# Placing steps cut into nine column ranges, with the selected bit in PSUM

## The diff under test

A placing step works on nine ranges of columns (eight of 484 and one of 480) instead of the whole width. For two ranges at a time the selected bit goes to banks 4 and 5 of PSUM; the product of bit and place goes to `moved`, and the places whose bit is set are cleared by a comparison of the bit with 0 times the place, instead of by subtracting `moved`. The addition of the moved entries goes by the same nine ranges, all of it in SBUF as before.

```diff
+        PLACE_W = 484
...
                 k = c // 2 - 1
+                ranges = [(a, min(a + PLACE_W, EC + TC)) for a in range(0, EC + TC, PLACE_W)]
                 if k:
                     e.wait_ge(moved_loaded, 16 * 2 * k)
-                    own(e.tensor_tensor(places, places, moved[:, :], ALU.add))
+                    for a, b in ranges:
+                        own(e.tensor_tensor(places[:, a:b], places[:, a:b], moved[:, a:b], ALU.add))
                 settle()
...
-                own(e.tensor_scalar(moved[:, :], places, k, 1, ALU.logical_shift_right, ALU.bitwise_and))
-                settle()
-                own(e.tensor_tensor(moved[:, :], moved[:, :], places, ALU.mult))
-                settle()
-                e.tensor_tensor(places, places, moved[:, :], ALU.subtract).then_inc(moved_made, 1)
+                for n in range(0, len(ranges), 2):
+                    pair = [(ab, bank[:, 4 + m, 0:ab[1] - ab[0]].bitcast(I32)) for m, ab in enumerate(ranges[n:n + 2])]
+                    for (a, b), bit in pair:
+                        own(e.tensor_scalar(bit, places[:, a:b], k, 1, ALU.logical_shift_right, ALU.bitwise_and))
+                    settle()
+                    for (a, b), bit in pair:
+                        own(e.tensor_tensor(moved[:, a:b], bit, places[:, a:b], ALU.mult))
+                    settle()
+                    for (a, b), bit in pair:
+                        own(e.scalar_tensor_tensor(places[:, a:b], bit, 0, places[:, a:b], ALU.is_equal, ALU.mult))
+                    settle()
+                e.sem_inc(moved_made, 1)
```

## The program it belongs to

```python
src = jnp.concatenate([edge_index[0], loops])
dst = jnp.concatenate([edge_index[1], loops])
e = jax.nn.leaky_relu(a_src[src] + a_dst[dst], negative_slope=0.2)
e_max = jax.ops.segment_max(e, dst, num_segments=M)
ee = jnp.exp(e - e_max[dst])
denom = jax.ops.segment_sum(ee, dst, num_segments=M)
alpha = ee / (denom[dst] + 1e-16)
msg = h[src] * alpha[:, :, None]
agg = jax.ops.segment_sum(msg, dst, num_segments=M).reshape(M, HEADS * NUM_EXPERTS) + b_gat
...
topk_s, topk_i = jax.lax.top_k(scores, TOP_K)
w = jax.nn.softmax(topk_s, axis=-1)
for ei in range(NUM_EXPERTS):
    g = jnp.where(topk_i == ei, w, 0.0).sum(-1)
    hh = jax.nn.gelu(x @ W1[ei] + b1[ei], approximate=False)
    out = out + g[..., None] * (hh @ W2[ei] + b2[ei])
```

## The kernel as it stood

| | before |
|---|---|
| timed runs, median (lowest to highest) | 8626.14 us (8624.44 to 8636.79) |
| span of the profiled execution | 8970.5 us |
| GpSimd (POOL) busy | 5015.0 us, 56% |
| VectorE (DVE) busy | 3779.2 us, 42% |
| TensorE (PE) busy | 3224.9 us, 36% |
| ScalarE (ACT) busy | 1782.2 us, 20% |
| gathers of line 1277: busy, count | 4396.1 us, 4352 |
| their share of the chain that ended last | 49% |

### One profiled run, no edit

The page is one execution under the profiler, slowest core; times in us unless marked ns, Lnnn a source line. Parts: engine busy times, 40 slices in busy tenths (PEclk is TensorE's granted clock), DMA queues, the critical chain, the costliest instruction groups (busy, mean ns, idle before and its releaser), DMA issues.

```text
span 8970.5 us, 47299 instructions
## 1 busy us (share of the span) xinstructions
PE 3224.9 (36%) x14234; PEld 1538.7 (17%) x14234; DVE 3779.2 (42%) x3541; ACT 1782.2 (20%) x2553; POOL 5015.0 (56%) x4952
## 2 busy tenths in 40 slices
PE   3556766664122222222222222222222222200477
PEld 2334444342010000000001000000010000000122
DVE  5998888886223222322232223221111111111599
ACT  1345554442111111111111111111111111100000
POOL 0111111113777777777777777776666666675541
PEclk8778888887565666565665665656565656555555
DMA  1000000001122221212222212111111111111355
GB/s 46 23 25 29 30 31 31 23 30 51 43 57 62 56 61 49 66 48 63 52 64 54 61 49 66 48 48 29 34 29 36 33 32 32 30 21 18 118 175 174
DMA packets 284764, 455.16 MB, mean 51 GB/s; under 512 B 121214, under 2 KB 204382, under 8 KB 262366
## 3 DMA queue, kind: packets, MB, share of 16 engines
q1 hardware_dynamic: 134760, 395.02, 12.1%
q0 software_dynamic: 147648, 56.99, 6.4%
q10 hardware_dynamic: 2208, 1.05, 0.0%
HBM read 231.29 MB, written 221.42 MB: 50 GB/s over the span
## 4 chain that ended last, share of the span: by engine, by line
POOL 49%; issue 19%; another core or an unknown queue 3%; PE 3%; DVE 2%; DMA 0%; POOLq 0%; ACT 0%; DVEq 0%; ACTq 0%; SPq 0%
POOL gath L1277 49%; PE bank L1519 3%; DVE yo L1492 1%; DVE fin L1497 0%; POOL idx L1272 0%; DMA gate_rows<-gate_dram 0%; DVE s L1453 0%; POOL first L1707 0%; DVE sc L1450 0%; DVE sc L1447 0%; DVE sc L1445 0%; DVE sc L1462 0%; DVE key_b L573 0%; DVE sc L1463 0%
## 5 line engine op out<-in xcount | busy, mean ns | idle before, releaser
L1277 POOL DMA_INDIRECT gath<-node_rows,idx x4352 | 4396.1, 1010 | 1666.9 <-issue 1358.9
L1239 PE MATMUL bank<-xm,w_s 128*128 128x512 f32 x1024 | 665.1, 798 | 3241.2 <-ACT scratch_i L1256 2889.0
L1182 DVE TENSOR_SCALAR scratch_i<-bank,b_s 128x512 f32<-128x512 f32 x256 | 192.0, 750 | 3385.1 <-remote 1898.6
L1246 PE MATMUL bank<-scratch_i,w_s 128*128 128x512 f32 x1024 | 796.0, 936 | 1024.6 <-issue 656.5
L1239 PEld LDWEIGHTS bank<-xm,w_s 128*128 128x128 f32 x1024 | 248.5, 262 | 3682.9 <-ACT scratch_i L1256 3087.8
L1259 ACT ACTIVATE bank<-diff 128x256 f32<-128x256 f32 x68 | 26.3, 387 | 4272.4 <-DVE diff L1212 2140.7
L1035 POOL TENSOR_TENSOR scratch_i<-xc,dst_f 128x480 f32<-128x480 f32 x64 | 85.2, 1332 | 1303.8 <-ACT dst_f L952 1303.8
L1195 DVE TENSOR_TENSOR adst_in<-bank,gath 128x256 f32<-128x256 f32 x68 | 53.4, 785 | 1263.7 <-DMA gath<-node_rows,idx 890.8
L1246 PEld LDWEIGHTS bank<-scratch_i,w_s 128*128 128x128 f32 x1024 | 277.2, 291 | 1503.9 <-issue 1349.0
L1519 PE MATMUL bank<-gate_rows,choose 4*128 4x512 f32 x512 | 449.7, 1066 | 105.4 <-DVE yo L1492 68.7
L1256 ACT ACTIVATE scratch_i<-bank,b_s 128x512 f32<-128x512 f32 x512 | 344.7, 686 | 574.2 <-remote 252.0
(11 more groups left out here) (215 smaller groups left out, 5694.9 us busy)
## 6 DMA issues: line engine op xcount, KB each, us to landing
gath<-node_rows,idx POOLq DMA_INDIRECT x4352
y_dram<-scratch_i SPq DMA_DIRECT2D x64, 1024.0 KB
yo<-y_dram SPq DMA_DIRECT2D x64, 1024.0 KB
edge_rows<-rows SPq DMA_DIRECT2D x68, 768.0 KB
line<-moved SPq DMA_DIRECT2D x21, 2048.0 KB
moved<-line SPq DMA_DIRECT2D x20, 2048.0 KB
scratch_i<-in_x SPq DMA_DIRECT2D x64, 256.0 KB, 2.7
x_dram<-x SPq DMA_DIRECT2D x64, 256.0 KB, 2.2
```

Source lines behind the costliest of these rows:

```text
L1182: e.tensor_scalar(yt[par][:, ex, :], bank[:, 2 + b, :], b2_s[:, ex:ex + 1], None, ALU.add).then_inc(y_evac[b], 1)
L1239: e.matmul(bank[:, k % 2, :], w1_s[:, k // 2, P * (k % 2):P * (k % 2) + P], xm[par][:, :], start=True, stop=True).then_inc(up_full, 1)
L1246: m = e.matmul(bank[:, 2 + b, :], w2_s[:, ex, k, :], hid[:, 2 * ex + k, :], start=k == 0, stop=k == 1)
L1277: e.indirect_dma_start(gath[par][:, j, :], None, node_rows, bass.IndirectOffsetOnAxis(ap=idx[par][:, j:j + 1].bitcast(U32), axis=0)).then_ ...
```

## Timing with the edit

The edit saved 2.9% of the run time.

The changed kernel takes 8375.11 us (median of four runs, 8372.94 to 8383.43) against 8625.78 us before, a ratio of 0.9711 with a 95% interval of 0.9697 to 0.9725: 250 us faster, outside the forecast range of 8430 to 8640 us on the fast side.

The account below looks back on a forecast made before the run. GpSimd's row gathers were taken to set the pace in chunks 2 to 42; 8.1 us saved in each of 20 placing steps gave 8626 - 162 = 8464 us. It predicted 8470 us, between 8430 and 8640.

Parts of the forecast that it names:

- the gathers and not VectorE are the path: Chunks 2 to 42: GpSimd's row gathers set the pace; VectorE's 24 us per step, against 16.5 us, fits its idle time.
- the operations with an operand in PSUM do not hold a gather: Placing step: multiplication and masking read PSUM and should stop blocking; a gather under such a product took 0.97 us.
- The price of a range: Placing step: a range of 484 columns costs about 0.66 us, nine ranges 6 us per operation, 24 us per step.
- The step that failed: Addition, all in SBUF: from 4.1 us lost for 4.69 us of work, 6 us of short additions lose about 5.2 us.
- The prediction's sum: Placing steps: 13.3 - 5.2 = 8.1 us saved per step, 162 us over 20 steps, from 8626 to 8464 us.
- the old loss: Old placing step: gathers meeting its four whole-width operations lose 13.3 us per step.
- The way to a slower kernel: GpSimd's 8.59 us waits for an unnamed releaser absorb freed time: about 60 us more, 8690 us; chance of slower overall 0.19.
- The fear that the extraction still holds gathers: Bit extraction in the placing step: if it still blocks, its nine ranges leave a gain of 50 us or less.

## Looking back

### Why the gain was larger than predicted

**Main cause.** GpSimd's row gathers set the time of this stage, and a gather that starts under a VectorE instruction with two inputs in SBUF waits until that instruction ends; the fast extraction of the bit from SBUF to SBUF holds one too. The whole-width instructions, three of 4.7 us and one of 2.4 us, cost the gathers 13.7 us in a placing step; the changed step costs them 1.2 us. Summed over all placing steps, the loss falls from about 273 us in a clean profile of the old kernel to about 28 us in the new one. These 245 us are nearly all of the 250.7 us by which the timed median fell.

**What was right.** That the gathers and not VectorE are the path: VectorE became 109 us busier while the kernel got faster, and with another nine copies per step (the moved entries read from PSUM by the addition) it became faster still, 8346.67 us. That the operations with an operand in PSUM do not hold a gather: 0.95 us under each, and 0.94 us under a product of 2.68 us that reads PSUM. The price of a range: 0.66 us, though back to back the nine additions take 5.24 us and not 6.

**The step that failed.** The prediction scaled the loss under the addition by its work: 4.1 us lost for 4.69 us in one instruction, so 5.2 us for 6 us in nine. It is the length of one instruction that counts. With the nine additions joined to one again and all else kept, the kernel took 8434.33 us, 59 us more, and lost 4.3 us per step in the additions; the nine lose 1.2 us, as three gathers wait 0.3 to 0.5 us each for the next boundary. The prediction's sum (8626 us less 20 steps of 13.3 - 5.2 us, 8464 us) has 104 us for this term, against about 28 us in the trace for all that is left of the loss: 76 of the 89 us between the sum and the outcome. Another 7 us are the old loss, 266 us in the sum and about 273 us in the clean profile.

**What the prediction gave the credit to.** It took PSUM for the cause and the cut for a detail. With the cut alone, everything in SBUF, the kernel took 8385.06 us, a ratio of 0.9727 (0.9714 to 0.9740) to the kernel before, against 0.9711 (0.9697 to 0.9725) with PSUM: 236 us below the kernel before timed beside it, against 251 us, and the intervals overlap. Short ranges are enough without PSUM. Whether PSUM is enough without short ranges was not run; the 2.68 us product above speaks for it. One thing helps the cut: VectorE waits for its own instructions behind every second range in three of the operations. Without those waits, in runs of nine, the cut alone took 8425.25 us; with such waits in the addition as well, 8373.83 us without PSUM and 8359.70 us with it.

**The way to a slower kernel.** The prediction feared that GpSimd's waits of 8.59 us and more would swallow the freed time, up to 8690 us. These stood in the old kernel's first profile, whose span was 344 us above the timed median. In a second profile (span 8618.4 us) no gather waits more than 0.8 us: the waits belonged to one execution, and there was nothing for the freed time to turn into. Four chunks of the stage without placing steps, for which the prediction had 364 us, take 323 us there. A span far from the timed runs should have settled this at once.

**The fear that the extraction still holds gathers.** From SBUF to SBUF it does: one such whole-width extraction added to each step cost 34 us (a gather of 2.58 us with 2.43 us of it). With its result in PSUM, by ranges, the gathers take 0.95 us.

The Trainium skill, "SBUF — State Buffer", § Who interferes with whom, states that a VectorE instruction with two SBUF inputs contends with a GpSimd instruction that reads SBUF, that one in a mode with two ports contends with GpSimd, and that one with at most one SBUF input outside those modes does not. The traces agree: 5.24 us under a whole addition, 2.58 us with the whole extraction (whose mode no trace names; its pace is twice the addition's), 0.95 us under the PSUM forms. The same page of the Trainium skill, § A bandwidth-pool intuition that's wrong (but worth ruling out), gives a release about 115 ns behind the end of such a VectorE operation. The extraction shows 0.11 us where the gather had started just ahead of it, but 0.81 us where it had started 0.25 us into it.

**What stays open.** Additions of 128 columns back to back (0.2 us apart) held a gather for 6.16 us, through some 25 instruction ends, and the kernel took 8456.34 us; 242 columns (0.32 us apart) took 8357.22 us. In one of the 20 steps with 128 columns a gather started within 0.03 us of the first addition and none was held, so the alignment counts too. A wait behind every fourth of the short ones cured it (8361.01 us). Why the boundaries stop working between these widths was not found. Nor is it shown how the waits help: with 484 columns two ranges and a wait take 1.27 us, close to the gathers' 1.25 us, and the gathers end 0.9 us behind a boundary between two ranges, so pace may do it rather than the gap.

### What to carry to other kernels

Where GpSimd issues indirect DMAs on the critical path, judge VectorE's work beside it by the length of each instruction and where its operands lie, not by its sum: here whole-width instructions with two SBUF inputs, and a fast extraction from SBUF to SBUF, each held a gather to their end. Cut them to ranges and try several widths (here 242 columns, four to a gather, did best of those back to back, and 128 did worst of the cut ones), try a wait behind every second, or read one operand from PSUM; more VectorE time is a fair price where VectorE has slack. Compare a profile's span with the timed runs before a wait in it is made a rival.

### What was unexpected in the hardware

- How a held gather ends goes by when it started. One that starts under an instruction with two SBUF inputs, or 0.25 us into the fast extraction, ends 0.8 to 0.9 us behind that instruction's end, so nearly its whole work still lies ahead of it. One that starts 0.04 us ahead of the extraction ends 0.11 us behind it.
- Shorter is not always better: 1, 4, 9, 18 and 34 additions per step gave 8434, 8371, 8375, 8357 and 8456 us.
